# Attention loop: context transposes behind the value products, context statistics behind the product with C, second sum and norm one step on

## What was changed

PE transposes the next batch's context behind the values instead of ahead of the keys, and ACT evacuates it behind the values instead of behind the first key block. The semaphores that guard T0 and T1 follow the new order. DVE takes the context statistics after the product with C, and the moments and the variance each one addition later. The second sum and norm of a tile move from step 3 to step 0 of the next group, with their reciprocal root on POOL; the turn of the result stays in step 0 but goes behind the values. The last tile's sum and norm stay where they were.

```diff
@@ POOL @@
-                if r == 3 and two:
-                    rstd(brstd[:, 1, :], bvar[:, 1, :], 1, P, bvar_ready[1], brstd_ready[1], g - 1)
+                if r == 0 and has_third(g):
+                    rstd(brstd[:, 1, :], bvar[:, 1, :], 1, P, bvar_ready[1], brstd_ready[1], g - 2)
+                if r == 3 and is_int(g, TT + 1):
+                    rstd(brstd[:, 1, :], bvar[:, 1, :], 1, P, bvar_ready[1], brstd_ready[1], TT)
@@ DVE @@
-                if ahead:
-                    context_stats(b + 2, g * 2 + (r // 2 + 1), p)
                 if before:
                     h, m = before
                     n = h * DB + m + 1
                     read_block(h, m)
+                if ahead:
+                    context_stats(b + 2, g * 2 + (r // 2 + 1), p)
                 if before:
...
                         if i == 0:
                             dve.wait_ge(read_ready, n)
-                            if ahead:
-                                dve.wait_ge(cs_done, (b + 3) * NT)
                         else:
                             dve.wait_ge(sum_ready, (n - 1) * SUM_STEPS + i)
+                            if i == 1 and ahead:
+                                dve.wait_ge(cs_done, (b + 3) * NT)
                         state_add(n, i)
-                        if i == 0 and ahead:
+                        if i == 1 and ahead:
                             context_moments(b + 2, p)
-                        if i == 1 and ahead:
+                        if i == 2 and ahead:
                             context_var(b + 2, p)
...
-                if r == 3 and two:
-                    second_sum(g - 2)
+                if r == 0 and has_third(g):
+                    second_sum(g - 3)
+                if r == 3 and is_int(g, TT + 1):
+                    second_sum(TT - 1)
                 if attend:
                     softmax_scale(b, p)
                 if r == 1 and one:
                     first_norm(g - 1)
-                if r == 3 and two:
-                    second_norm(g - 2)
+                if r == 0 and has_third(g):
+                    second_norm(g - 3)
+                if r == 3 and is_int(g, TT + 1):
+                    second_norm(TT - 1)
@@ ACT @@
                 if attend:
                     key_out(b, p, 0)
-                    if not is_int(b, B - 1):
-                        context_out(b + 1, 1 - p)
...
                 if attend:
                     for n in range(NT):
                         value_out(b, p, n)
+                    if not is_int(b, B - 1):
+                        context_out(b + 1, 1 - p)
@@ PE @@
-                    if isinstance(b, int) and b <= 2:
+                    if isinstance(b, int) and b <= 1:
                         at_least(pe, cT_evac[half], b * (2 - half))
                     else:
-                        pe.wait_ge(pT_evac[half], b - 2)
+                        pe.wait_ge(pT_evac[half], b - 1)
...
-                    if isinstance(b, int) and b >= B - 2:
+                    if is_int(b, B - 1):
                         pe.wait_ge(pT_evac[n], b)
                     else:
-                        pe.wait_ge(cT_evac[n], (b + 3) * (2 - n))
+                        pe.wait_ge(cT_evac[n], (b + 2) * (2 - n))
...
-                if attend and not is_int(b, B - 1):
-                    context_transpose(b + 1, 1 - p)
                 if attend:
                     keys(b, p)
...
-                if r == 0 and has_third(g):
-                    turn_end(g - 3)
...
                 if attend:
                     values(b, p)
+                    if not is_int(b, B - 1):
+                        context_transpose(b + 1, 1 - p)
+                if r == 0 and has_third(g):
+                    turn_end(g - 3)
```

## The computation

```python
x = x + xattn(_layernorm(x), ctx_768)   # 32 batches of 32 tokens, 512 features; 257 context rows of 384
x = x + ssm(_layernorm(x))              # selective scan along the 32 tokens, 16 states per feature
x = x + moe_ffn(_layernorm(x))          # 8 experts, top 2, plus a shared expert

# xattn (16 heads of 32)
xn, xfn = layernorm(x), layernorm(ctx)
q, k, v = xn @ q_w + q_b, xfn @ k_w + k_b, xfn @ v_w + v_b
y = softmax(q k^T / sqrt(32)) v
# ssm
delta = softplus(x @ Wd + bd); Bm = x @ Wb + bb; Cm = x @ Wc + bc
h = exp(delta * A) * h + (delta * x) * B
y = sum_n h * C + x * D_skip
```

## Baseline

| What | Value |
|---|---|
| Time, median of 3 | 1396.36 us (1395.51 to 1397.63) |
| Profiled execution | 1395.87 us, span 1394.1 us, granted clock 0.959 |
| Busy over the span | PE 89%, DVE 67%, ACT 52%, POOL 7% |
| One group of four steps, 329.9 to 411.1 us (81.2 us) | PE busy 75.52, DVE 73.44, ACT 57.25 |
| Step 3 of it, 351.0 to 372.5 us | PE 17.25, DVE 17.31, ACT 15.22, clock 1.00 |
| Step 0 of the next, 372.5 to 391.8 us | PE 19.12, DVE 18.87, ACT 12.10, clock 0.91 |
| Starts of the keys (L1372) | 330.06 (step 2), 351.56 (3), 373.89 (0), 392.46 (1), 411.79 (2) |
| Waits of over 2 us of PE's context transposes for a norm of DVE (L679) | 2.39 before 209.55 us; 4.16, 4.31, 4.31, 4.30, 4.23 before 290.82, 372.56, 454.30, 536.03, 617.70 us |
| Second sum and its statistics on DVE (L842 to L772) | 365.72 to 367.68 us |

### One profiled run, no edit

The page is one execution under the profiler, slowest core; times in us unless marked ns, Lnnn a source line. Parts: engine busy times, 40 slices in busy tenths (PEclk is TensorE's granted clock), DMA queues, the critical chain, the costliest instruction groups (busy, mean ns, idle before and its releaser), DMA issues.

```text
span 1394.1 us, 20259 instructions
## 1 busy us (share of the span) xinstructions
PE 1244.0 (89%) x6638; PEld 977.6 (70%) x6639; DVE 931.7 (67%) x1407; ACT 722.7 (52%) x1736; POOL 92.6 (7%) x143
## 2 busy tenths in 40 slices
PE   2899998989899998989927799999999999999980
PEld 1377776867776686777724365698988989999870
DVE  7232349999898999989798853345456554566663
ACT  1255558667676766767654601244445344455550
POOL 5000000000000000000000004000000000000004
PEclk9999999999999999999957989999999999999995
DMA  6021021211202020120131006325466645566736
GB/s 224 3 53 27 17 88 28 87 27 38 64 15 87 26 82 21 34 76 5 61 125 61 0 0 214 112 91 156 157 185 181 193 141 164 179 185 212 231 113 199
DMA packets 153819, 138.16 MB, mean 99 GB/s; under 512 B 25138, under 2 KB 126820, under 8 KB 151588
## 3 DMA queue, kind: packets, MB, share of 16 engines
q1 hardware_dynamic: 150148, 125.22, 28.7%
q0 software_dynamic: 3616, 12.23, 2.6%
HBM read 122.54 MB, written 12.78 MB: 97 GB/s over the span
## 4 chain that ended last, share of the span: by engine, by line
PE 83%; DVE 8%; ACT 3%; issue 3%; POOL 2%; DMA 1%; DVEq 0%; POOLq 0%; ACTq 0%; SPq 0%
PE K L1372 12%; PE K L1380 11%; PE T L1553 10%; PE K L1553 10%; PE S L1561 8%; PE S L1390 4%; PE S L1443 3%; PE Y L1417 3%; PE T L1434 3%; PE K L1434 3%; PE R L1486 2%; PE K L1326 2%; PE Y L1561 2%; PE T L1358 2%; PE Y L1418 2%
## 5 line engine op out<-in xcount | busy, mean ns | idle before, releaser
L1024 DVE TENSOR_TENSOR w_part<-ffn,w_part 128x1536 fp32r<-128x1536 f32 x91 | 159.8, 1756 | 91.1 <-ACT w_part L1276 90.6
L1372 PE MATMUL K<-work 128*128 128x257 f32 x768 | 179.2, 390 | 0.0
L1380 PE MATMUL K<-work 128*128 128x512 f32 x384 | 170.0, 592 | 0.0
L1165 ACT ACTIVATE work<-work 128x124 f32<-128x124 f32 x512 | 157.8, 391 | 16.6 <-DVE work L804 11.1
L1372 PEld LDWEIGHTS K<-work 128*128 128x128 f32 x768 | 146.1, 196 | 24.2 <-ACT work L1128 3.4
L1553 PE MATMUL T<-xgT,w_part 128*128 128x256 f32 (+1 forms) x1056 | 155.8, 297 | 3.3 <-DVE xgT L1030 3.3
L1553 PEld LDWEIGHTS T<-xgT,w_part 128*128 128x128 f32 x1056 | 148.5, 189 | 14.5 <-issue 6.1
L1553 PE MATMUL K<-xgT,w_part 128*128 128x256 f32 (+1 forms) x1056 | 155.1, 296 | 0.0
L1276 ACT CAST w_part<-ffn 128x1536 fp32r<-128x1536 f32 x91 | 134.1, 1476 | 27.6 <-PE Y L1561 27.3
L1553 PEld LDWEIGHTS K<-xgT,w_part 128*128 128x128 f32 x1056 | 145.8, 190 | 0.0
L804 DVE TENSOR_TENSOR_SCAN work<-work 128x2048 f32<-128x2048 f32 x32 | 141.3, 4417 | 0.9 <-ACT work L1165 0.3
(11 more groups left out here) (189 smaller groups left out, 1781.0 us busy)
## 6 DMA issues: line engine op xcount, KB each, us to landing
ffn<-in_L_ffn_Wg SPq DMA_DIRECT2D x91, 256.0 KB, 2.9
ffn<-in_L_ffn_Wu SPq DMA_DIRECT2D x91, 256.0 KB, 3.2
ffn<-in_L_ffn_Wd SPq DMA_DIRECT2D x91, 256.0 KB, 3.7
work<-bc_scratch SPq DMA_DIRECT2D x16, 1024.0 KB, 4.7
work<-in_ctx SPq DMA_DIRECT2D x32, 384.0 KB, 3.4
ffn<-slot_rows SPq DMA_DIRECT2D x9, 768.0 KB, 4.7
slot_outs<-y_out SPq DMA_DIRECT2D x8, 512.0 KB, 3.4
x_sb<-in_x SPq DMA_DIRECT2D x2, 1024.0 KB, 6.8
```

Of the source, the lines that this page charges most:

```text
L1024: dve.tensor_tensor(w_part[:, c % WS, 1, :, :], w_raw[:, c % WS, :, :], w_part[:, c % WS, 0, :, :], ALU.subtract).then_inc(w_low, 1)
L1165: act.activation(later(decay[:, n, :]), later(dt[:, m, :]), ACT.Exp, scale=A_sb[:, m, n:n + 1]).then_inc(decay_ready, 1)
L1372: ins = mm(KV[m % 2][:, 0:N], k_w_sb[:, c, m * P:(m + 1) * P], ctxT[:, p, c, 0:N], start=(c == 0), stop=(c == CB - 1))
L1380: ins = mm(KV[n % 2][:, :], ctxT[:, p, c, n * P:(n + 1) * P], v_w_sb[:, c, :], start=(c == 0), stop=(c == CB - 1))
```

## Expected

PE and DVE were taken to set the pace by turns. About 1 us for each of five middle groups, plus some 1 us at 209 us, less a little at the loop's end, gave 5 us: 1391 us, range 1380 to 1400.

## On the chip

Run time went up by 1.9%.

| Kernel | Median us | Runs (us) |
|---|---|---|
| before | 1396.99 | 1395.51 to 1397.79 |
| after | 1424.01 | 1419.97 to 1425.22 |

The change makes the kernel slower: the ratio is 1.019, with a 95% interval of 1.0167 to 1.0213, which is 27.0 us on the medians. The profiled execution of after took 1424.77 us (span 1423.0 us), 28.9 us of span above before.

The account below looks back on a forecast made before the run.

Parts of the forecast that it names:

- the loss at the loop's end: At the end of the loop: a little time lost, with no number given, subtracted from the summed gains.
- the step of the middle groups in which the norm is now made: Step 0, middle groups: DVE takes on 2.4 us; PE's turn waits about 2 us, taking up what PE would gain.
- the wait was right: Between steps 3 and 0, keys wait for ACT's context evacuation; only some 0.8 us of PE's 4.31 us gap goes.
- the sign wrong: Middle groups: the change makes them faster, by about 1 us for each of five, 5 us.
- that shorter step: DVE's step 3: loses about 2.4 us of second sum and norm, which go to DVE's step 0.
- a wait of 2 us: PE's turn in step 0 of the middle groups: should wait about 2 us for the second norm.
- a short wait of PE for ACT: Step 1: this wait should go, since the context evacuation no longer stands ahead of ACT's decays; no size given.
- 1 us where the transposes waited 2.39 us at 209 us: At 209 us, where PE's context transposes waited 2.39 us: a gain of some 1 us.
- The way to the other side: PE's step 0 wait exceeds 2 us and the gap behind step 3 stays: 1.5 us per five groups, 1404 us.

## Review

### Why the prediction was wrong

The prediction said 1391 us, 5 us faster, within 1380 to 1400; the kernel took 1424.01 us, 27.0 us slower. Two steps failed: the loss at the loop's end, put at "a little" without a reason, and the step of the middle groups in which the norm is now made, taken as even. Neither accounts for the miss alone: with the loss at the end taken away the kernel still took 1410.13 us.

**The main cause is at the end of the loop, and the prediction gave it "a little".** The change moves each tile's second sum and norm on DVE one step on, into the step in which PE turns the norm's result. In the last group no attention is left; PE's list there holds the products of the shared expert, four runs of eight of them behind the turn of tile 6. DVE starts that step with hidden blocks of the shared expert, whose second waits for PE's earlier product and ACT's silu until 785.14 us, does its state-space block, and finishes the norm at 796.5 us; PE's turn waits 12.11 us, and the products behind it with it, where before the turn ran at 769.54 us with no wait, since the norm had been made a step earlier. The first product after the wait also ran 4.97 us in place of 3.60. With that one tile's sum and norm put back the kernel took 1410.13 us: 13.9 of the 27.0 us.

**The middle groups: the wait was right, the sign wrong.** The prediction said that the keys of step 0 would wait for ACT, whose context evacuation now stands behind 16 decays and the values, so that PE's gap of 4.31 us would keep all but 0.8 us and change its releaser from DVE to ACT. That is what the trace shows: waits of 4.0 to 4.35 us, released by the context evacuation, and 22.05 us from the keys of step 3 to those of step 0 became 21.57, 0.48 us less (0.3 to 0.8 us less in the five groups). But it then took step 0 as even, and added a gain. From step 0 to step 1 PE took 21.24 us in place of 18.85. Of these 2.4 us, 1.6 are the keys themselves: they ran 8.27 us after the gap, 6.70 before, and 5.37 without a gap. Before, the six context transposes came first after the gap and took some of the slow clock (1.27 us, 0.82 without a gap); in after the keys take all of it, and here it also lasted longer. The other 0.8 us stand at PE's turn, which now waits 0.60 us for the norm. This group is one of the two dearest: from the keys of step 3 to those of step 1 the five middle groups took 0.6 to 1.9 us more than before, where the prediction had each gain 1 us. PE's granted clock shows this (columns: stretch in us, its length, busy time of PE, PEld, DVE, ACT and POOL, clock, DMA share, GB/s), first in the kernel before:

```profile
373.89:376.00 2.11, 2.11 (x7) 1.69 (x7) 2.11 (x1) 0.00 (x0) 0.00 (x0) 0.52 0.27 58
376.00:378.00 2.00, 2.00 (x11) 1.76 (x10) 2.00 (x4) 1.59 (x4) 0.00 (x0) 1.00 0.37 136
```

and in the kernel after:

```profile
545.37:549.40 4.03, 4.03 (x10) 3.20 (x11) 3.89 (x2) 1.19 (x4) 0.00 (x0) 0.50 0.00 0
551.40:553.50 2.10, 2.10 (x12) 1.83 (x11) 0.39 (x1) 1.61 (x5) 0.00 (x0) 1.00 0.00 0
```

0.50 is 1.2 GHz and 1.00 is 2.4 GHz. PE had stood still for 4.2 to 4.3 us ahead of both. In three groups of after the keys ran 6.88 to 7.15 us, and the clock cost there no more than in before (1.5 to 1.8 us over 5.37); in three it cost 2.9 to 3.0 us. Why it is longer in some was not tried. The Trainium skill, page "TensorE: Matmul & The Clock Gate", section "What's actually happening", says that the gate has only two states, half and full rate; the stretches above agree, for the 0.52 holds a change: up to 375.80 us the clock of that stretch was 0.50.

**The two parts do not add.** With only PE's transposes of the context, ACT's evacuation and DVE's statistics of it moved (the context part), the kernel took 1403.74 us, 6.6 us slower than before. With only the second sums and norms and their turn moved it took 1413.68 us, 16.5 us slower, of which some 14 are the wait at the end. The sum is 23.1 us; both together cost 27.0. The reason stands in one pair of steps. With the sums alone, DVE reaches the context norm earlier and the gap of PE shrinks from 4.30 to 2.24 us; step 3 to 0 falls to 19.64 us. With the context part in, step 3 to 0 takes 21.57 us whether DVE's step 3 has the sum and norm or not, because the keys wait for ACT's list and not for DVE; the prediction had this right and gave that shorter step no gain. The gain of the one part needs the order that the other part takes away. Of its cost in step 0, the turn's wait stays, at 0.60 us (1.70 us with the sums and norms alone).

**Smaller terms that missed.** The prediction gave PE's turn in the middle groups a wait of 2 us; it was 0.60 to 0.88 us, since PE came later, behind slower keys and the context transposes that now stand ahead of the turn; with the sums and norms alone it was 1.70 us. It expected that step 1 would lose a short wait of PE for ACT; the wait of the scores is still 1.25 us, and a new wait of 0.17 us for the evacuation of the keys came with it. It expected to gain 1 us where the transposes waited 2.39 us at 209 us; the keys there now wait 4.35 us for ACT and run 8.36 us in place of 5.47, and the two steps around them took 41.32 us in place of 38.39. In the second step of the loop, where no outputs stood between the transposes and the keys to cover the evacuation, the keys wait 1.44 us for it.

**The way to the other side was named, and sized at the wrong place.** The prediction's slower case was PE's turn waiting for the second norm, at 1.5 us in each of five middle groups, 1404 us. The wait came as 0.6 to 0.9 us in those, and as 12.50 and 12.11 us in the two groups behind the last keys, which the prediction did not look at. Of these the first cost some 2 us, since PE had waited in that place before as well (6.96 us for ACT ahead of the last outputs); the second cost 14.

**A better order of ACT's list did not mend it.** With the evacuation of values and context put ahead of the 16 decays in step 3, the keys of step 0 started 17.18 us after those of step 3 in place of 21.57, but their third block then waited 2.92 us for the evacuation of the first ones behind the same decays, and the kernel took 1428.15 us. The Trainium skill, page "Trainium Architecture — The Big Picture", section "Inside one NeuronCore", says that every engine has an instruction stream of its own and meets the others only through semaphores; here the 4.73 us of decays moved from in front of one evacuation to in front of another, and the wait moved with them.

**Where the other 13 us are.** The traces divide most of them by place; in the profiled executions they are 14.8 us by the last turn ahead of the last group. By the same keys near the end of the loop the kernel was 11.9 us late (649.51 against 637.60 us in before), with the context part alone 7.4 (644.95), and with the sums and norms alone 0.6 (638.17). So about 4 us of the loop's loss come only with both parts. Between the last keys and the last group, where the turn of tile 5 waits 12.50 us, another 2.1 us are lost; with the sums and norms alone it was 1.8 us, with the context part alone nothing. What is left open is why some gaps cost more of the clock than others, which is part of the 4 us: in one and the same group, behind the same wait of 4.23 us, the keys ran 8.27 us with the whole change and 7.11 with the context part alone.

### What to carry to other kernels

When a producer is moved one step on, find its consumer in the other engine's list in every stage in which the step occurs, the last groups above all: where the consumer now stands in the same step as the producer, everything behind it in that list can wait, and two engines that overlapped take turns. What such a wait costs depends on what stood in its place before: of two like it here, 12.50 us cost some 2 us and 12.11 us cost 14. A gap whose releaser is changed is not a gap removed: follow the new releaser's list back, here 16 decays ahead of two evacuations, and see which work comes first behind the gap, for here that work ran at the slow clock. Two moves that each look at the same gap should be timed apart, since the order that one makes can take away what the other one gains.

### What the runs showed of the hardware

The clock's cost after a gap of one length was not constant: behind waits of 4.0 to 4.4 us the same 24 matmuls of the keys ran 6.88, 7.13, 7.15, 8.27, 8.31 and 8.36 us, against 5.37 us with no wait ahead. For a sum in this kernel, 1.5 to 3 us have to be added to each such gap, and in the kernel before it was 1.6 to 1.8 us for a like gap, spread over transposes and keys. A gap of half the length cost as much in some places and nearly nothing in another: with the sums and norms alone moved, PE stood still for 2.24 us and the transposes and keys behind it ran 1.8 us longer; behind 2.40 us in an earlier group of the same run they ran 0.87 and 5.46 us, at a granted clock of 1.00.
